# Loading a pair's tokens in seven parts, with the engines' orders searched anew

## What was changed

The load of a pair's tokens becomes seven loads of a seventh each, every one with a semaphore of its own. Part b is issued when part b of the rows of the pair before has been copied, and `yt` of batch b waits for part b only. The slots of nearly all steps on all engines are replaced, and so the orders. The arithmetic of the steps is unchanged. Cut to the steps around the load, DVE's routing and GpSimd's scatters:

```diff
-    ("tok", ((),), 0, dict(
-        sp=(140.16,))),
+    ("tok", BATCHES, 0, dict(
+        sp=(133.409, 133.732, 141.671, 141.672, 141.684, 142.33, 147.642,))),
     ("yt", BATCHES, 0, dict(
-        pe=(151.55, 155.26, 156.93, 167.76, 171.89, 173.73, 178.35,),
-        dve=(164.35, 165.43, 168.95, 169.94, 175.83, 177.45, 180.76,))),
+        pe=(152.969, 152.974, 156.93, 166.921, 173.613, 177.566, 178.35,),
+        dve=(162.095, 162.534, 166.197, 169.94, 176.082, 177.45, 179.738,))),
...
     ("rw", BATCHES, 1, dict(
-        act=(117.28, 121.8, 128.4, 131.66, 138.77, 141.63, 143.56,))),
+        act=(113.349, 116.36, 118.159, 121.527, 124.179, 134.332, 143.106,))),
...
     ("gate_e", ((),), 1, dict(
-        act=(143.38,))),
+        act=(137.847,))),
...
-    ("route_d", ((),), 2, dict(
-        dve=(0.41,))),
+    ("route_d", ((),), 1, dict(
+        dve=(155.826,))),
     ("queue_a", ((),), 2, dict(
-        dve=(7.17,))),
+        dve=(6.007,))),
...
     ("sc", tuple((j,) for j in range(J)), 2, dict(
-        pool=(3.32, 4.36, 9.63, 10.67, 11.71, 12.75, 13.79, 14.83, 20.1, 21.14, 22.18, 23.22, 34.06, 42.72,
...
+        pool=(3.826, 4.866, 10.136, 11.176, 12.216, 13.256, 14.296, 15.336, 20.606, 21.646, 22.686, 23.726,
+            24.381, 24.438, 25.301, 26.341, 27.1, 27.381, 35.256, 35.442, 36.209, 36.296, 37.249, 37.336,
...
     ("b_sc", dict(
-        pool=(4.99, 15.46, 30.68, 44.83, 68.16, 79.67, 97.51, 115.38, 122.58, 129.79, 154.86, 159.11,))),
+        pool=(5.061, 15.206, 43.364, 45.961, 71.686, 81.983, 98.593, 113.97, 114.289, 114.479, 114.67, 142.457,))),
...
-                if name == "tok" and not (isinstance(n, int) and n == 0):
-                    sp.wait_ge(*at("xn_act", n, 0))
+                if name == "tok" and n > 0:
+                    sp.wait_ge(*at("xn_act", n - 1, a[0] + 1))
                     sp.sem_inc(S["loading"], 1)
-                    load_tok(n)
+                    load_tok(n, a[0])
...
-            def load_tok(n):
-                src = xp[row(n)]
-                if not isinstance(n, int):
-                    src = src.rearrange("o i m -> (o i) m")
-                src = src.rearrange("i (p j c) -> (i p) j c", p=64, c=C)
-                sp.dma_start(x_tok[:, :, :], src).then_inc(S["x_loaded"], 16)
+            def load_tok(n, b):
+                js = slice(JB * b, JB * b + JB)
+                src = xp[n].rearrange("i (p j c) -> (i p) j c", p=64, c=C)
+                sp.dma_start(x_tok[:, js, :], src[:, js, :]).then_inc(S[f"x_loaded{b}"], 16)
...
                 elif name == "yt":
                     b = a[0]
                     dve.wait_ge(*filled(n, name, b))
-                    if b == 0:
-                        dve.wait_ge(*at("x_loaded", n, 16))
+                    dve.wait_ge(*at(f"x_loaded{b}", n, 16))
```

More of the change, by code:

```diff
@@ L97 @@
     ("clear", tuple((k,) for k in range(OPENED)), 0, dict(
-        sp=(0, 0, 17.24, 118.4, 121.84, 122.26, 122.68, 126.97, 127.07, 130.43, 131.23, 131.54, 131.8,))),
+        sp=(0, 15.064, 18.834, 23.636, 45.622, 50.217, 70.534, 122.313, 128.443, 133.247, 137.744, 141.652,
+            141.661,))),
     ("tx", GROUPS_OF_ROWS, 0, dict(
-        pe=(1.99, 6.42, 9.46, 9.62, 10.24, 10.34, 14.89, 23.93, 25.28, 25.61, 28.13, 31.41, 32.09, 33.21,),
-        act=(11.16, 11.28, 11.41, 12.17, 12.42, 13.82, 15.49, 27.34, 30.95, 32.05, 32.54, 34.07, 34.22, 35.54,))),
+        pe=(2.115, 5.989, 8.431, 11.289, 12.343, 13.217, 13.402, 22.917, 24.616, 25.96, 31.41, 31.75, 32.09,
+            33.21,),
@@ L102 @@
+        act=(6.952, 11.199, 11.479, 12.039, 12.389, 13.281, 15.965, 31.246, 31.534, 31.932, 32.952, 33.594,
+            34.22, 35.54,))),
     ("raw_free", ((0, 0), (0, 1), (1, 0), (1, 1)), 0, dict(
-        sp=(15.52, 15.8, 15.93, 46.62,))),
+        sp=(4.616, 6.372, 116.083, 138.713,))),
     ("stats", tuple((i, k) for i in range(2) for k in range(4)), 0, dict(
-        dve=(17.52, 25.99, 29.83, 34.98, 38.52, 42.94, 45.01, 46.91,))),
+        dve=(17.52, 25.99, 30.966, 36.116, 39.061, 43.8, 46.146, 46.91,))),
@@ L106 @@
     ("gs", ((),), 0, dict(
-        pe=(48.03,),
-        act=(3.75,),
-        dve=(49.74,))),
+        pe=(48.546,),
+        act=(5.292,),
+        dve=(48.569,))),
     ("gs_end", ((),), 0, dict(
-        dve=(49.82,))),
+        dve=(52.907,))),
     ("norm", tuple((r,) for r in range(4)), 0, dict(
-        act=(55.26, 61.23, 78.96, 96.55,))),
+        act=(55.654, 60.615, 79.241, 83.629,))),
     ("cv", CONV_BATCHES, 0, dict(
-        pe=(57.29, 62.98, 82.72, 94.73, 103.22, 107.54, 129.95, 137.06,),
@@ L116 @@
-        act=(64.53, 68.79, 87.6, 105.73, 108.1, 112.45, 142.5, 150.85,))),
-    ("tok", ((),), 0, dict(
-        sp=(140.16,))),
+        pe=(57.716, 64.975, 84.715, 98.067, 105.215, 106.118, 131.344, 139.259,),
+        act=(61.397, 68.79, 87.972, 103.774, 114.176, 114.358, 148.567, 150.85,))),
+    ("tok", BATCHES, 0, dict(
+        sp=(133.409, 133.732, 141.671, 141.672, 141.684, 142.33, 147.642,))),
     ("yt", BATCHES, 0, dict(
-        pe=(151.55, 155.26, 156.93, 167.76, 171.89, 173.73, 178.35,),
-        dve=(164.35, 165.43, 168.95, 169.94, 175.83, 177.45, 180.76,))),
+        pe=(152.969, 152.974, 156.93, 166.921, 173.613, 177.566, 178.35,),
+        dve=(162.095, 162.534, 166.197, 169.94, 176.082, 177.45, 179.738,))),
@@ L122 @@
     ("ln_m", tuple((0, b) for b in range(NB)), 1, dict(
-        dve=(8.47, 9, 13.66, 14.2, 16.35, 21.81, 22.05,))),
+        dve=(9.286, 9.816, 12.847, 13.66, 16.856, 20.856, 22.697,))),
     ("ln_x", tuple((0, b) for b in range(NB)), 1, dict(
-        dve=(9.92, 12.05, 14.74, 19.13, 20.74, 22.89, 23.43,))),
+        dve=(9.92, 12.05, 14.74, 19.13, 19.581, 22.89, 23.43,))),
     ("ln_sq", tuple((0, b) for b in range(NB)), 1, dict(
-        act=(11.55, 14.87, 16.48, 20.33, 22.6, 24.63, 26.72,))),
+        act=(12.399, 14.87, 16.48, 19.751, 22.6, 25.934, 27.12,))),
@@ L128 @@
     ("ln_v", tuple((0, b) for b in range(NB)), 1, dict(
-        dve=(13.12, 15.81, 19.66, 21.28, 23.96, 25.36, 29.19,))),
+        dve=(13.12, 15.81, 18.562, 21.157, 24.769, 26.169, 29.19,))),
     ("ln_r", ((0,),), 1, dict(
-        dve=(30.35,))),
+        dve=(30.345,))),
     ("ln_c", tuple((0, b) for b in range(NB)), 1, dict(
-        dve=(33.26, 33.8, 34.34, 35.36, 41.4, 47.6, 48.64,))),
+        dve=(30.561, 33.26, 33.935, 35.3, 41.34, 47.446, 47.6,))),
     ("k", BATCHES, 1, dict(
-        pe=(34.68, 39.04, 39.54, 43.61, 46.18, 49.44, 50.94,),
@@ L136 @@
-        dve=(37.85, 40.49, 41.93, 45.9, 48.5, 53.33, 54.75,))),
+        pe=(34.68, 36.659, 38.059, 43.61, 46.18, 49.44, 50.656,),
+        dve=(37.062, 40.49, 41.93, 44.413, 48.5, 53.33, 54.466,))),
     ("qv", HALVES, 1, dict(
-        pe=(33.9, 35.29, 37.22, 40.33, 41.38, 42.83, 44.23, 45.29, 46.79, 48.67, 50.83, 52.11, 53.2, 53.58,),
-        act=(35.11, 36.78, 37.85, 38.92, 40.53, 42.71, 44.23, 44.97, 45.72, 46.08, 46.43, 51.09, 56.21, 57.23,),
-        dve=(35.89, 40.12, 41.03, 42.47, 44.54, 45.54, 46.44, 48.14, 49.66, 52.96, 55.77, 59.05, 60.78, 62.52,))),
+        pe=(33.9, 35.29, 37.22, 40.33, 41.38, 42.83, 44.23, 45.29, 46.91, 48.79, 50.95, 52.767, 53.7, 53.812,),
@@ L141 @@
+        act=(34.88, 39.045, 39.941, 41.656, 42.572, 45.466, 46.271, 49.256, 50.671, 54.8, 55.227, 56.33, 57.35,
+            57.635,),
+        dve=(36.589, 40.12, 41.03, 44.408, 44.41, 45.208, 47.108, 48.14, 49.78, 53.08, 54.726, 59.17, 60.9,
+            62.64,))),
     ("qs", BATCHES, 1, dict(
-        dve=(54.4, 56.14, 57.68, 59.41, 61.15, 62.89, 64.39,))),
+        dve=(54.389, 56.129, 57.669, 59.41, 61.001, 62.741, 65.818,))),
     ("kmax", ((),), 1, dict(
-        dve=(57.55,))),
+        dve=(54.937,))),
@@ L145 @@
     ("exp", ((0,), (1,)), 1, dict(
-        act=(57.92, 65.89,))),
+        act=(57.458, 66.248,))),
     ("kt", BATCHES, 1, dict(
-        pe=(61.83, 62.65, 67.09, 69.7, 71.48, 73.26, 73.71,),
-        act=(63.65, 64.19, 70.02, 72.13, 72.31, 75.26, 75.84,))),
+        pe=(61.83, 62.65, 67.09, 69.389, 71.169, 72.949, 73.762,),
+        act=(63.65, 64.19, 70.02, 72.13, 72.31, 75.84, 76.268,))),
     ("ksum", ((),), 1, dict(
-        dve=(66.61,))),
+        dve=(64.922,))),
     ("cx", BATCHES, 1, dict(
-        pe=(67.91, 68.8, 70.59, 71.93, 74.16, 76.22, 77.29,),
@@ L154 @@
-        dve=(69.13, 70.59, 72.08, 72.46, 77.35, 77.74, 78.12,))),
+        pe=(67.91, 70.59, 71.088, 71.93, 74.16, 77.29, 77.616,),
+        dve=(68.752, 70.59, 71.45, 72.08, 77.35, 77.74, 78.12,))),
     ("qn", BATCHES, 1, dict(
-        dve=(69.33, 70.82, 73.7, 77.61, 79.93, 81.24, 85.13,),
-        pool=(68.8, 69.44, 70.57, 71.71, 77.46, 83.8, 86.49,))),
+        dve=(68.903, 70.82, 73.7, 77.61, 80.13, 81.785, 85.33,),
+        pool=(71.763, 73.19, 75.628, 75.805, 76.717, 79.363, 84.872,))),
@@ L158 @@
     ("m", ((),), 1, dict(
-        pe=(79.2,),
-        dve=(79.07,))),
+        pe=(78.978,),
+        dve=(79.688,))),
     ("qb", BATCHES, 1, dict(
```

(99 more changed lines are left out.)

## What the kernel has to compute

```python
x = x + _L0_conv_ref(_gn(x), L0_conv_kernel)        # relu(conv(group norm))
t = _to_tokens(x)                                   # (32, 3136, 64)
t = t + _L1_attn_ref(_ln_t(t), ...)                 # K softmax over tokens, Q over channels, context, Wr
t = t + _L1_ffn_ref(_ln_t(t), ...)                  # top 2 of 8 experts, gelu(x W1 + b1) W2 + b2
x = _from_tokens(t, x)
```

## Where the time went without the edit

| what | value |
| --- | --- |
| median of 3 runs | 3026.66 us |
| the profiled execution | 3030.93 us |
| its span | 3029.2 us |
| busy PE / DVE / ACT / POOL over the span | 2621.2 (87%) / 2241.7 (74%) / 1870.6 (62%) / 1798.8 us (59%) |
| the chain that ended last | DVE 33%, PE 31%, issue 13%, POOL 9%, ACT 9% |
| the load into `x_tok` (16 issues of 1568 KB) | lands 6.6 us after its issue |

### Its profile

The page is one execution under the profiler, slowest core; times in us unless marked ns, Lnnn a source line. Parts: engine busy times, 40 slices in busy tenths (PEclk is TensorE's granted clock), DMA queues, the critical chain, the costliest instruction groups (busy, mean ns, idle before and its releaser), DMA issues.

```text
span 3029.2 us, 59798 instructions
## 1 busy us (share of the span) xinstructions
PE 2621.2 (87%) x19582; PEld 1461.8 (48%) x19582; DVE 2241.7 (74%) x5086; ACT 1870.6 (62%) x3378; POOL 1798.8 (59%) x1781
## 2 busy tenths in 40 slices
PE   3786786889999999999999999999999977659996
PEld 2454454545454545454555544454545443226664
DVE  3588888887878888787979797878888876324443
ACT  2254353456767677676766676767676755537774
POOL 0014354537575757575757667575757575767776
PEclk7897887989999999999999999999999997979998
DMA  7924142241625343443535252625352422236662
GB/s 152 220 97 113 47 111 79 88 141 54 179 77 167 90 153 105 138 122 124 134 100 157 87 155 58 184 63 166 91 159 76 135 71 64 83 105 183 174 165 72
DMA packets 358050, 358.84 MB, mean 118 GB/s; under 512 B 247403, under 2 KB 273142, under 8 KB 351920
## 3 DMA queue, kind: packets, MB, share of 16 engines
q1 hardware_dynamic: 305776, 276.21, 34.2%
q0 software_dynamic: 51968, 78.81, 7.8%
HBM read 268.47 MB, written 151.99 MB: 139 GB/s over the span
## 4 chain that ended last, share of the span: by engine, by line
DVE 33%; PE 31%; issue 13%; POOL 9%; ACT 9%; SPq 3%; DMA 1%; POOLq 0%; DVEq 0%; ACTq 0%
PE psum L1007 9%; POOL out L795 7%; PE psum L1097 3%; PE psum L1030 3%; ACT xpad L838 3%; PE psum L1076 2%; POOL rows L789 2%; PE psum L1060 2%; PE psum L1106 2%; DVE QT L1348 2%; ACT h_sb L914 1%; DVE lnv L1277 1%; PE psum L1022 1%; DVE y_w L1582 1%; ACT xpad L863 1%
## 5 line engine op out<-in xcount | busy, mean ns | idle before, releaser
L789 POOL DMA_INDIRECT rows<-R,place_at x784 | 797.9, 1018 | 394.6 <-issue 276.1
L795 POOL DMA_INDIRECT out<-o_sb,xb x624 | 648.0, 1039 | 436.0 <-DVE o_sb L1588 235.8
L1007 PE MATMUL psum<-xpad,conv_w 128*64 128x392 f32 x3072 | 535.7, 500 | 23.9 <-ACT xpad L838 23.6
L914 ACT ACTIVATE h_sb<-psum,wb 128x512 f32<-128x512 f32 x624 | 394.5, 684 | 178.9 <-PE psum L1097 163.1
L1007 PEld LDWEIGHTS psum<-xpad,conv_w 128*64 128x64 f32 x3072 | 218.5, 137 | 333.0 <-issue 332.4
L1097 PE MATMUL psum<-xts,wb 64*128 64x512 f32 x1248 | 360.9, 655 | 20.2 <-ACT h_sb L914 19.9
L1106 PE MATMUL psum<-h_sb,wb 128*64 128x512 f32 x1248 | 326.5, 619 | 23.5 <-ACT h_sb L914 18.2
L771 POOL TENSOR_TENSOR QT<-QT,q_sum 112x512 f32<-112x512 f32 x112 | 120.9, 1094 | 282.1 <-DVE q_sum L1535 281.6
L795 POOL DMA_INDIRECT out<-o_sb,xpad x216 | 219.8, 1018 | 83.8 <-issue 69.8
L1030 PE MATMUL psum<-WT,conv_y 128*112 128x256 f32 x896 | 226.8, 391 | 30.6 <-DVE QT L1510 23.1
L863 ACT COPY xpad<-psum 128x448 f32<-128x448 f32 x224 | 135.9, 650 | 135.7 <-PE psum L994 134.0
(11 more groups left out here) (223 smaller groups left out, 5214.3 us busy)
## 6 DMA issues: line engine op xcount, KB each, us to landing
rows<-rows SPq DMA_DIRECT2D x236, 264.0 KB, 7.6
xb<-rows SPq DMA_DIRECT2D x156, 264.0 KB, 2.8
wb<-w_of SPq DMA_DIRECT2D x156, 258.5 KB, 3.3
R<-w_of SPq DMA_DIRECT2D x108, 258.5 KB, 2.9
x_tok<-in_x SPq DMA_DIRECT2D x16, 1568.0 KB, 6.6
raw<-in_x SPq DMA_DIRECT2D x32, 448.0 KB
xpad<-rows SPq DMA_DIRECT2D x108, 132.0 KB
raw<-in_x SPq DMA_DIRECT2D x32, 440.0 KB
```

The source lines that it names most:

```text
L789: pool.indirect_dma_start(rows[:, :], bass.IndirectOffsetOnAxis(ap=place_at[:, j:j + 1], axis=0), R[:, j, :], None) \
L795: pool.indirect_dma_start(out_rows, bass.IndirectOffsetOnAxis(ap=block_rows[:, t, COL_ID:COL_ID + 1].bitcast(U32), axis=0), tokens[:, t, : ...
L914: act.activation(h_sb[:, e, q, :], psum[:, HB0 + e, :], ACT.Gelu, bias=w2b[:, i, e, 2 * C + q:2 * C + q + 1]).then_inc(S["h_ready"], 1)
L1007: ins = pe.matmul(dst[64 * i:64 * i + 64, 0:CBL], conv_w[:, t, :], xpad[:, i, r0:r0 + CROWS, dx:dx + HW], start=(t == 0), stop=(t == 5))
```

## Measured

About level: a run takes 0.47% more time than it did.

The changed kernel takes 3040.28 us, the median of 5 runs (3038.84 to 3042.61), where the kernel before took 3026.66 us, now the median of 5 runs as well: a ratio of 1.0047 with a 95% interval of 1.0035 to 1.0059. It is slower by 13.6 us. The profiled execution took 3039.59 us, its span is 3037.9 us.

What follows compares the result with a forecast made beforehand. TensorE's 9 us of idle time bounded middle turns, VectorE's serial work early ones. Gains of 1.5 us in some five early turns and 0.6 us in some eleven middle ones, 14 us in all, gave 3012 us, range 2984 to 3034.

Steps and rivals of the forecast that it cites:

- the term for the middle turns: In some eleven middle turns, the new order gains 0.6 us each, as TensorE has only about 9 us of idle time.
- Moving the third add ahead of `queue_a`: From the adds to the transposes, 3.6 us leave the path in each of 16 turns, 58 us at most, mostly handed back.
- The hole: In VectorE's chain of waits, the 3.6 us that `queue_a` takes between the second add's end and the third's start.
- The early turns: In some five early turns, where VectorE's serial work, first routing, sets the pace, the new order gains 1.5 us each.
- The split of the load: Ahead of the first adds, seven smaller loads take away almost nothing; only 1.8 us of idle time, once, could be transfer.
- The strongest way to the other side: GpSimd's moved scatters and packed stores delay combining and block loads, 2 us in eleven turns: 3041 us; slower over 0.3%: 0.19.

## Looking back

### Why the prediction was wrong

The forecast was 3012 us (2984 to 3034) with 0.52 for faster. The kernel takes 3040.28 us, 0.47% more.

**The main cause** is the clock of TensorE. In the new orders TensorE waits 1.88 us in place of 1.30 us for `ctx_m`, the product of VectorE that the step `m` of the attention reads, and in every one of ten middle turns the granted clock then falls from 2.4 to 1.2 GHz for 3.4 us; in four of them it falls once more later. The ten turns take 1638.5 us in place of 1615.9, with TensorE busy 23.7 us longer for the same products. That is 14 falls where the kernel before has one. Thirteen more stretches of 3.41 us at half speed are 13 x 3.41 / 2 = 22.2 us of delay, nearly all of the 22.6. Five TensorE products that nothing reads, issued ahead of that wait with everything else as changed, left one of the 14 falls and brought the ten turns to 1618.1 us and the kernel to the time of before (ratio 1.0000, 0.9990 to 1.0009). The other way round, the old orders with `ctx_m` made twice, so that the wait grew to 1.64 us in most middle turns, lost 0.37%, and the same kernel with the five products ahead of the wait lost nothing (ratio 1.0002). What brings the four later falls, about 49 us behind `m`, is not shown: they follow the gates' products of 16 columns, which the six other turns make as well; kernels without a fall behind `m` have up to two such later falls in these turns as well.

The wait is longer because `ctx_m` takes VectorE 1.44 us in place of 0.86 us: two multiplications of GpSimd lie across it where one did. The last section shows the rows.

The Trainium skill describes a related case in "TensorE: Matmul & The Clock Gate", section "A second HAM failure mode: psum-queue depth-cycling": a kernel that cycles through PSUM banks, and whose TensorE idles briefly between groups of products often enough, moves between the two clock levels and pays for it in throughput. This trace shows the same pattern from another source: TensorE waits for other engines, 1.9 us or less each time in the ten turns, and the clock record has 0.50 and 1.00 in turn.

**The step that failed** is the term for the middle turns, a gain of 0.6 us in each of some eleven. Each of the ten middle turns lost 2.3 us on average (22.6 us over ten). The term rested on a bound: TensorE busy for 150.93 of 160 us at full granted clock, so that an order can change only some 9 us of idle time. That took the duration of the products as given, whatever the order. But the idle time in a middle turn is 9.1 us on average before and 9.0 us after, and the loss lies in the busy part, 152.5 us a turn before and 154.9 us after for the same products. An order does not only move idle time; by where it leaves it, it decides whether the products behind it run at full speed.

**Moving the third add ahead of `queue_a`**, the last part of the routing of the pair before, was to take 3.6 us off the path from the adds to the transposes. The hole was read rightly from the chain, but filling it gave nothing. The transposes of the next pair no longer wait for an add in the middle turns. The expected 0.6 us a turn did not come: with the clock held up by the five unread products, a middle turn takes 161.6 to 161.7 us where the kernel before takes 161.2 to 161.5 us. TensorE's idle time as a whole stayed, and other waits grew. TensorE's waits over the ten middle turns (engine, line, what it waited for: us, times, longest), before:

```profile
PE psum L1055 <- DVE ctx_m L1550: 13.2, 10, 1.5
...
PE psum L1097 <- ACT h_sb L914: 7.0, 20, 0.6
PE psum L994 <- DVE x_tok L1491: 6.8, 10, 0.8
...
PE psum L1123 <- ACT xts L927: 4.3, 10, 0.4
```

and after:

```profile
PE psum L1103 <- ACT h_sb L920: 20.4, 39, 0.8
PE psum L1061 <- DVE ctx_m L1555: 18.8, 10, 1.9
PE psum L1129 <- ACT xts L933: 13.6, 10, 1.4
```

The 6.8 us of waits for an add are gone, and the three waits in these last rows are longer than those of the same steps before by 13.4 us (`h_sb`), 5.6 us (`ctx_m`) and 9.3 us (`xts`).

**The early turns** were to give 1.5 us each. The four turns from pair 0 to pair 4 take 538.7 us after and 544.3 us before, 1.4 us a turn. But two kernels with the old order of VectorE, the one with the split load alone and the one with GpSimd's new order alone, take 537.4 and 537.2 us in their profiled executions, and the two with `ctx_m` made twice 543.5 and 540.2 us. So this gain is not shown to be the order's.

**The split of the load** was judged rightly as worth almost nothing by itself: the kernel before with the split load alone gave a ratio of 0.9984 (0.9972 to 0.9997), and in the changed kernel no wait for the load stands in the list of VectorE's waits ahead of the tokens.

**The strongest way to the other side** had the time nearly exactly (3041 us), and that is luck, for its cause was wrong. It was to be GpSimd, with its scatters moved together and its stores packed behind waits, which hold up VectorE's combining and the loads of blocks. All these scatters and stores are still there in the kernel with the five unread products, which takes the time of before. GpSimd's new order alone, in the kernel before, gave 0.9986 (0.9975 to 0.9996). Its old order in the changed kernel gave 1.0048 (1.0031 to 1.0065), as slow as the change, but by another wait: there TensorE waits up to 1.73 us for GpSimd's multiplications, four microseconds ahead of `m`, and the clock falls. So the 1.88 us wait needs GpSimd's new order and the new orders of the other engines together; which of their moved steps it takes was not tried.

### What to carry to other kernels

When TensorE is the busiest engine, compare its busy time per turn for the same number of products before and after: if it grew, look at the granted clock and then at the wait just ahead of the fall, for idle time that has only been moved can still slow the products behind it. Where such a wait can't be shortened, a few products that nothing reads, issued ahead of it, can hold the clock; here five of them brought two kernels back to the time of before. If a wait grew, see whether the work that it waits for began later or took longer: here a product that takes 0.3 us by itself took 1.44 us, because two multiplications of another engine lay across it. A search that takes durations as fixed does not see this, so a found order wants a look at the clock column turn by turn; the mean over the whole run hid it here.

### What the runs showed of the hardware

A difference of 0.25 us in one wait decided on 1.5 to 2.0 us: within one kernel, the old orders with `ctx_m` made twice, turns with a wait of 1.39 or 1.40 us ran on at full clock and took 161.3 to 161.4 us, and turns with 1.63 or 1.64 us that lost the clock behind it took 162.9 to 163.3 us. The length of one wait is not all that counts: one turn with 1.64 us kept its clock behind `m`, and in the changed kernel with GpSimd's old order the clock also fell at a wait of 1.31 us, with another wait of 0.69 us only 1.1 us of products ahead of it.

The wait ahead of `m` in the changed kernel grew because a product on VectorE became longer; it begins 0.3 us behind the end of TensorE's last product in both kernels. VectorE's `ctx_m` and GpSimd's multiplications at the same spot (start us, us, engine, line, operation, names, shapes), before:

```profile
1365.10 0.86 DVE L1550 TENSOR_TENSOR ctx_m<-ctx_s,head_mask 128x128 f32<-128x128 f32 x1
...
1364.74 1.07 POOL L771 TENSOR_TENSOR QT<-QT,q_sum 112x512 f32<-112x512 f32 x1 [0.17 <-DVE q_sum L1535]
```

and after:

```profile
1366.06 1.44 DVE L1555 TENSOR_TENSOR ctx_m<-ctx_s,head_mask 128x128 f32<-128x128 f32 x1
...
1365.23 2.11 POOL L777 TENSOR_TENSOR QT<-QT,q_sum 112x512 f32<-112x512 f32 x2
```

It takes 0.58 us more, which is just what the wait grew by, and it ends 0.16 us after the second of two multiplications of GpSimd that now lie across it; before, it ended 0.15 us after the one that did. At the last pair of the kernel before, no multiplication lies across it:

```profile
2497.60 0.29 DVE L1550 TENSOR_TENSOR ctx_m<-ctx_s,head_mask 128x128 f32<-128x128 f32 x1
```

The eight traces hold this product 160 times. It takes 0.29 to 0.30 us in the 37 cases in which no multiplication of GpSimd lies across it, 0.49 to 1.17 us in the 103 with one, and 1.41 to 1.45 us in the 20 with two; in all 123 it ends 0.14 to 0.16 us after the last of them. The issue of an indirect DMA by GpSimd across it does not lengthen it (0.29 to 0.30 us). So a product of 0.3 us on VectorE waits until GpSimd's multiplications are over, and the second of two can go ahead of it although it begins after it. The cases with two are the middle turns of the changed kernel, without and with the five unread products; with GpSimd's new order alone, or the other engines' alone, it is one at most. The Trainium skill says in "SBUF — State Buffer", section "Who interferes with whom", that a VectorE instruction with two inputs in SBUF contends with a GpSimd instruction that reads SBUF. These times agree with that. No run took GpSimd's multiplications away from `ctx_m` in the changed kernel, so how much of the 13.6 us this alone would give back is open.
